# A quarter of the transposed adjacency kept in HBM, and small work moved from VectorE to GpSimd

### What is the reference?

```python
h = maximum(layernorm(x), 0)
msg = h @ W + B
sens = exp(-(1/adj - 1)**2 / (2 * 0.5**2))
x = x + where(adj < 1, sens, 0) @ msg                 # layer 1
h = maximum(layernorm(x), 0)
h = relu(adj @ h @ gcn_w + gcn_b)                     # layer 2
h = layernorm(h) * ln_g + ln_b
x = x + mamba(h)      # conv, silu, softplus, scan over the 8192 rows with 16 states
```

### Which lines change?

Chunks 3, 7, 11 and 15 of each group are transposed in layer 1 without the mask. VectorE copies them from PSUM to a buffer in SBUF, from which the mask is taken and which is stored in HBM (64 MB in all); layer 2 loads these chunks from there, does not transpose them, and has no ScalarE copy for them. In softplus two of VectorE's three correction operations go to GpSimd. In layer 1 the norm of a finished group, all but its statistics, goes to GpSimd. VectorE masks one chunk ahead.

```diff
+KEEP = 4
+RAWS = K // KEEP
+def raw(k):
+    return k % KEEP == KEEP - 1
...
 # layer 1, GpSimd: what VectorE had
+        def norm_group(g):
+            o = own * g + POOL_VARIANCE - 1 + NEWTON
+            for r in range(RB):
+                ins = nc.gpsimd.tensor_scalar(rows[:, r, :], x1[:, r, :], mean[:, r:r + 1], root[:, r:r + 1],
+                                              ALU.subtract, ALU.mult)
+            chain(ins, o + 1)
+            nc.gpsimd.tensor_scalar(h2[:, RB * g:RB * (g + 1), :], rows, 0.0, None, ALU.max).then_inc(h2_ready, 1)
+        for g in range(G):
+            variance(g)
+            newton(g)
+            norm_group(g)
...
 # layer 1, ScalarE
         def logarithm(g, k):
             c = K * g + k
+            if raw(k):
+                act.wait_ge(raw_masked, raw_no(g, k) + 1)
+                e = edge[:, k % EDGES, :]
+                nc.scalar.activation(e, e, ACT.Ln, bias=TINY).then_inc(ln_done, 2)
+                return
...
         with act.Fori(1, G) as g:
             for k in range(K):
+                if raw(k):
+                    weigh(g, k - 2)
                 logarithm(g, k)
-                weigh(g, k - 2)
+                if not raw(k):
+                    weigh(g, k - 2)
                 reciprocal(g, k)
...
 # layer 1, VectorE
+        def mask_raw(g, k):
+            c, n = K * g + k, raw_no(g, k)
+            q = k // KEEP
+            after(dve, raw_kept[q % 2], 16 * (RAWS // 2 * g + q // 2))
+            for s in range(2):
+                dve.wait_ge(turned, 2 * c + s + 1)
+                nc.vector.tensor_copy(stage[:, q % 2, s * 2 * BANK:(s + 1) * 2 * BANK], slot_of(g, k, s)
+                                      ).then_inc(copied, 1)
+            after(dve, mm_done, c - EDGES + 1)
+            dve.wait_ge(copied, 2 * n + 2)
+            a = stage[:, q % 2]
+            nc.vector.scalar_tensor_tensor(out=edge[:, k % EDGES, :], in0=a, scalar=1.0, in1=a, op0=ALU.is_lt,
+                                           op1=ALU.mult).then_inc(raw_masked, 1)
...
+        def group(g):
             for k in range(K):
-                mask(g, k)
+                if k % KEEP in (0, 1):
+                    masks_ahead(g, k)
                 if k == LAG + 1:
                     take_y(g - 1)
                 exponent(g, k - 2)
+                if k % KEEP == 2:
+                    masks_ahead(g, k)
+                if raw(k):
+                    mask_raw(g, k)
                 if k == LAG + 3:
                     add_x(g - 1)
-                if k == LAG + 4:
-                    variance(g - 1)
-                if k == LAG + 6:
-                    newton(g - 1)
-                if k == LAG + 7:
-                    norm_group(g - 1)
...
 # layer 1, TensorE: an unmasked chunk's first half has PSUM banks of its own
+    turn_ps = [ps[:, 0:2 * BANK], ps[:, 2 * BANK:4 * BANK], ps[:, 6 * BANK:8 * BANK]]
+            if raw(k):
+                pe.wait_ge(adj_here[k % SLOTS], 16 * (K // SLOTS * g + k // SLOTS + 1))
...
 # layer 2, transfers: a stored chunk's slot comes free with its product
+                    elif raw(k):
+                        sp.wait_ge(mm_done, K * g + k - SLOTS + 1)
...
+                    if raw(k):
+                        sp.dma_start(kept_rows, rows_turned[g, k // KEEP]).then_inc(adj_here[k % SLOTS], 16)
...
 # layer 2, TensorE
-                    if product_in(g):
+                    if product_in(g) and not raw(k):
                         turn(g, k, b)
...
 # layer 2, softplus, GpSimd
+                if k == 14 and prep_in(g):
+                    pool.wait_ge(low_ready, g)
+                    nc.gpsimd.tensor_tensor(low[:, :, :], sig[:, :, :], low[:, :, :], ALU.subtract
+                                            ).then_inc(low_diff, 1)
+                if k == 15 and prep_in(g):
+                    pool.wait_ge(low_diff, g)
+                    pool.wait_ge(soft_ready, g)
+                    nc.gpsimd.tensor_tensor(low[:, :, :], low[:, :, :], zr[:, :, :], ALU.add).then_inc(soft_sum, 1)
...
 # layer 2, softplus, VectorE
-            if (k, last) == (15, False):
-                dve.wait_ge(soft_ready, g)
-                chain(nc.vector.tensor_scalar(low[:, :, :], sig[:, :, :], 1.0, 1.0, ALU.add, ALU.subtract), o + 1)
-                chain(nc.vector.tensor_tensor(low[:, :, :], sig[:, :, :], low[:, :, :], ALU.subtract), o + 2)
-                chain(nc.vector.tensor_tensor(low[:, :, :], low[:, :, :], zr[:, :, :], ALU.add), o + 3)
+            if (k, last) == (14, False):
+                dve.wait_ge(soft_exp, g)
+                nc.vector.tensor_scalar(low[:, :, :], sig[:, :, :], 1.0, 1.0, ALU.add, ALU.subtract
+                                        ).then_inc(low_ready, 1)
+            if (k, last) == (15, True):
+                dve.wait_ge(soft_sum, g)
                 after(dve, da_ready, H * K * (g - 2))
                 nc.vector.scalar_tensor_tensor(out=dt[:, 1 - par], in0=conv[:, :, :], scalar=0.0,
                                                in1=low[:, :, :], op0=ALU.max, op1=ALU.add).then_inc(dt_ready, 1)
-            if (k, last) == (15, True):
                 dve.wait_ge(dt_ready, g)
```

More of the change, by code:

```diff
@@ L55, with raw_no, plain_no @@
 LN_EXP = "natural_log_exp_and_others"
+KEEP = 4
+RAWS = K // KEEP
+def raw(k):
+    return k % KEEP == KEEP - 1
+def raw_no(g, k):
+    return RAWS * g + k // KEEP
+def plain_no(g, k):
+    return (K - RAWS) * g + (KEEP - 1) * (k // KEEP) + k % KEEP
 def after(eng, sem, count):
@@ L91, with pool_variance_steps, pool_newton_steps @@
 VARIANCE = 7
+def pool_variance_steps(nc, stats, mean, var, diff):
+    return [
+        lambda: nc.gpsimd.tensor_tensor(mean, stats[:, :, 1], stats[:, :, 4], ALU.add),
+        lambda: nc.gpsimd.tensor_tensor(diff, stats[:, :, 1], stats[:, :, 4], ALU.subtract),
+        lambda: nc.gpsimd.tensor_tensor(var, stats[:, :, 2], stats[:, :, 5], ALU.add),
+        lambda: nc.gpsimd.tensor_scalar(mean, mean, 0.5, None, ALU.mult),
+        lambda: nc.gpsimd.tensor_scalar(diff, diff, 0.5, None, ALU.mult),
+        lambda: nc.gpsimd.tensor_tensor(diff, diff, diff, ALU.mult),
+        lambda: nc.gpsimd.tensor_scalar(var, var, 1.0 / D, EPS, ALU.mult, ALU.add),
+        lambda: nc.gpsimd.tensor_tensor(var, var, diff, ALU.add),
+    ]
+POOL_VARIANCE = 8
+def pool_newton_steps(nc, root, var, work):
+    return [
+        lambda: nc.gpsimd.tensor_tensor(work, root, root, ALU.mult),
+        lambda: nc.gpsimd.tensor_tensor(work, work, var, ALU.mult),
+        lambda: nc.gpsimd.tensor_scalar(work, work, -0.5, 1.5, ALU.mult, ALU.add),
+        lambda: nc.gpsimd.tensor_tensor(root, root, work, ALU.mult),
+    ]
 def newton_steps(nc, root, var, work):
@@ L104, with layer1 @@
 NEWTON = 4
-def layer1(nc, ctx, sem, x, adj, w0, b0, out, h2, adj_slot, ident, p, done):
+def layer1(nc, ctx, sem, x, adj, w0, b0, out, h2, adj_slot, ident, p, done, rows_turned):
     adj_v = adj.rearrange("(g r p) c -> g p r c", r=RB, p=P)
@@ L119, in layer1 @@
     edge = sb("edge", [P, EDGES, JB * GR])
+    stage = sb("stage", [P, 2, JB * GR])
     w0_sb = sb("w0_sb", [D, D])
@@ L137, in layer1 @@
     ps = ctx.enter_context(nc.psum_tensor("ps_layer1", [P, 8 * BANK], F32))
-    turn_ps = ps[:, 0:4 * BANK].rearrange("p (s c) -> p s c", s=2)
+    turn_ps = [ps[:, 0:2 * BANK], ps[:, 2 * BANK:4 * BANK], ps[:, 6 * BANK:8 * BANK]]
     acc = ps[:, 4 * BANK:5 * BANK]
@@ L158, in layer1 @@
     masked = sem("masked")
+    copied = sem("copied")
+    raw_masked = sem("raw_masked")
+    raw_kept = [done["raw_kept0"], done["raw_kept1"]]
     turned = done["turned"]
@@ L174, in layer1, with slot_of @@
     h2_ready = done["h2_ready"]
-    own = VARIANCE + NEWTON + 1
+    own = POOL_VARIANCE - 1 + NEWTON + 1
+    gstats_ready = sem("gstats_ready")
+    p_own = sem("p_own")
+    def slot_of(g, k, s):
+        own_banks = raw(k) and s == 0 and not (isinstance(g, int) and g == 0 and k < K - 1)
+        return turn_ps[2 if own_banks else s]
     def sync(sp):
@@ L188, in fetch_rows, with keep_raw @@
             sp.dma_start(x_in, x_v[g]).then_inc(xg_here, 16)
+        def keep_raw(g, q):
+            n = RAWS * g + q
+            sp.wait_ge(copied, 2 * n + 2)
+            sp.dma_start(rows_turned[g, q], stage[:, q % 2]).then_inc(raw_kept[q % 2], 16)
         def keep_rows(g):
@@ L206, in sync @@
                 p["load"](sp)
+            if k in (8, 12):
+                keep_raw(0, (k - 8) // 4)
         sp.wait_ge(msg_ps, K // 2)
@@ L215, in sync @@
                     keep_rows(g - 1)
+                if k in (0, 4):
+                    keep_raw(g - 1, 2 + k // 4)
+                if k in (8, 12):
+                    keep_raw(g, (k - 8) // 4)
         fetch_rows(G - 1)
+        keep_raw(G - 1, 2)
+        keep_raw(G - 1, 3)
     def keep_last_rows(sp):
@@ L240, in gpsimd, with variance, newton @@
             nc.gpsimd.tensor_tensor(v, v, wide(root0), ALU.mult).then_inc(normed, 1)
+        chain = Chain(pool, p_own)
```

(143 more changed lines are left out.)

### What does the profiler show before the change?

The page is one execution under the profiler, slowest core; times in us unless marked ns, Lnnn a source line. Parts: engine busy times, 40 slices in busy tenths (PEclk is TensorE's granted clock), DMA queues, the critical chain, the costliest instruction groups (busy, mean ns, idle before and its releaser), DMA issues.

```text
span 3249.3 us, 42552 instructions
## 1 busy us (share of the span) xinstructions
PE 3057.6 (94%) x13504; PEld 1827.7 (56%) x13504; DVE 2776.2 (85%) x2520; ACT 2504.0 (77%) x2956; POOL 796.3 (25%) x600
## 2 busy tenths in 40 slices
PE   4999999999999999999999999999999999999865
PEld 4665555555555655555655555655556555565422
DVE  7988888888888888870169999999999999999987
ACT  5899999999999999993466666667666676666642
POOL 3400000000000000000024444444444444444444
PEclk9999999999999999999999999999999999999978
DMA  7576666666667666665576766667776777667522
GB/s 223 162 207 191 197 197 196 192 199 189 201 195 208 194 197 200 195 179 163 177 247 250 269 254 249 249 241 277 260 248 248 257 267 262 246 242 264 204 90 83
DMA packets 329551, 696.18 MB, mean 214 GB/s; under 512 B 13865, under 2 KB 48178, under 8 KB 313010
## 3 DMA queue, kind: packets, MB, share of 16 engines
q1 hardware_dynamic: 329394, 694.28, 65.2%
HBM read 684.79 MB, written 9.44 MB: 214 GB/s over the span
## 4 chain that ended last, share of the span: by engine, by line
PE 33%; issue 29%; ACT 16%; POOL 12%; DVE 8%; SPq 1%; DMA 1%; ACTq 0%; POOLq 0%; DVEq 0%
PE ps_layer L470 14%; POOL y L783 10%; ACT edge L275 7%; ACT edge L269 7%; PE ps_layer L1123 6%; PE ps_layer L458 6%; PE ps_layer L1109 4%; DVE hs L1057 3%; ACT edge L261 1%; DVE adj_slot L337 1%; PE ps_layer L1158 1%; POOL whole L794 1%; PE ps_layer L1166 1%; DMA adj_slot<-in_adj_dram 1%; SPq L182 0%
## 5 line engine op out<-in xcount | busy, mean ns | idle before, releaser
L470 PE MATMUL ps_layer<-edge,msg 128*128 128x512 f32 x2048 | 939.7, 603 | 34.7 <-DVE yt L349 33.3
L1123 PE MATMUL ps_layer<-whole,h 128*128 128x512 f32 x2048 | 968.7, 596 | 0.0
L946 ACT ACTIVATE whole<-ps_layer 128x512 f32<-128x512 f32 x1024 | 555.9, 594 | 533.9 <-PE ps_layer L1109 533.0
L343 DVE SCALAR_TENSOR_TENSOR edge<-edge 128x2048 f32<-128x2048 f32 x256 | 600.0, 2344 | 156.0 <-ACT edge L275 155.9
L783 POOL TENSOR_TENSOR y<-y,hc 128x1024 f32<-128x1024 f32 x224 | 528.2, 2358 | 780.2 <-DVE hc L1066 779.9
L1057 DVE TENSOR_TENSOR_SCAN hs<-da,state,ps_layer 128x512 f32<-128x512 f32 x512 | 626.1, 1264 | 52.6 <-ACT da L930 44.2
L1109 PEld LDWEIGHTS ps_layer<-ident,adj_slot 128*128 128x128 f32 x4096 | 480.4, 142 | 279.8 <-issue 257.9
L470 PEld LDWEIGHTS ps_layer<-edge,msg 128*128 128x128 f32 x2048 | 376.3, 194 | 420.3 <-issue 418.7
L337 DVE SCALAR_TENSOR_TENSOR adj_slot<-adj_slot 128x2048 f32<-128x2048 f32 x256 | 588.4, 2298 | 17.4 <-DMA adj_slot<-in_adj_dram 16.2
L458 PEld LDWEIGHTS ps_layer<-ident,adj_slot 128*128 128x128 f32 x4096 | 468.0, 143 | 176.0 <-issue 86.3
L1109 PE MATMUL ps_layer<-ident,adj_slot 128*128 128x128 f32 x4096 | 543.9, 277 | 11.3 <-issue 7.6
(11 more groups left out here) (93 smaller groups left out, 1369.4 us busy)
## 6 DMA issues: line engine op xcount, KB each, us to landing
adj_slot<-in_adj_dram SPq DMA_DIRECT2D x512, 1024.0 KB, 5.8
bc_sb<-bc_rows SPq DMA_DIRECT2D x128, 1024.0 KB, 6.4
x_both<-in_x_dram SPq DMA_DIRECT2D x16, 256.0 KB, 6.3
out_dram<-x_both SPq DMA_DIRECT2D x16, 256.0 KB, 6.1
og<-out_dram SPq DMA_DIRECT2D x16, 256.0 KB, 7.0
out_dram<-og SPq DMA_DIRECT2D x16, 256.0 KB, 11.9
bc_rows<-xp SPq DMA_DIRECT2D x16, 64.0 KB, 2.2
b_bc<-in_L_gnn_B_dram SPq DMA_DIRECT2D x1, 512.0 KB, 15.9
```

The costliest lines, as they stand in the source:

```text
L343: nc.vector.scalar_tensor_tensor(out=e, in0=e, scalar=2.0, in1=e, op0=ALU.subtract, op1=ALU.mult).then_inc(expo_done, 1)
L470: ins = nc.tensor.matmul(acc, msg[:, j, :], edge[:, k % EDGES, b * GR:(b + 1) * GR], start=(j == 0), stop=(j == N // P - 1))
L946: nc.scalar.activation(whole[:, k % 2, b, :], bank(b % 2), ACT.Identity).then_inc(kept, 1)
L1123: ins = nc.tensor.matmul(acc, h2[:, j, :], whole[:, k % 2, b, :], start=first, stop=last)
```

### How long did it take before?

| | |
|---|---|
| median of 3 runs (range) | 3257.53 us (3257.5 to 3262.78) |
| the profiled execution, its span | 3251.05 us, 3249.3 us |
| busy TensorE, VectorE, ScalarE, GpSimd | 94%, 85%, 77%, 25% of the span |
| chain that ended last | PE 33%, issue 29%, ACT 16%, POOL 12%, DVE 8% |
| granted clock of TensorE, mean | 0.976 |
| HBM read, written | 684.79 MB, 9.44 MB |

### What was expected?

ScalarE was taken to bound layer 1, TensorE layer 2, with VectorE becoming layer 2's limit after the change. Layer 2's 77 us and two times 7 us made about -91 us, layer 1 cost perhaps 5 us: 3172 us, between 3130 and 3225.

### Faster or slower?

The kernel now needs 3.2% more time.

The changed kernel takes 3362.23 us (median of four runs, 3358.88 to 3366.87), the kernel before 3257.69 us on the same chip: a ratio of 1.0318, with a 95% interval of 1.03 to 1.0336. It is 104.5 us slower. The forecast was 3172 us.

What follows compares the result with a forecast made beforehand.

Steps and rivals of the forecast that it cites:

- Layer 1 was said to stay as it was, within 5 us: Layer 1: ScalarE's work is unchanged, VectorE's copies fit its idle time, short ScalarE stalls cost perhaps 5 us in all.
- The strongest way to a slower kernel: Layer 1: copies stand in ScalarE's chain, 2.5 us for each of 64 chunks, 160 us, about 3325 us; slower had 0.10.
- 91 us from layer 2: Layer 2: fewer transposes and less softplus work on VectorE shorten it by about 91 us in sum.
- The 14 us of the two groups ahead of the scan: Layer 2's two groups before the scan: TensorE is alone in front, so each gives the full 7 us.
- TensorE leads and VectorE follows: Layer 2: TensorE, busy 1260.25 of 1300 us, sets the pace; VectorE, busy 1226.55, follows closely.
- 5.5 us a group: Layer 2's 14 groups with product and scan: VectorE becomes the limit, so 5.5 us each instead of 7, 77 us.
- GpSimd was said to take the softplus operations in time: Layer 2: GpSimd, busy 594.38 of 1300 us, takes the moved operations in time.
- the price of a copy: Layer 1: a VectorE copy of 1,024 columns out of PSUM takes about 1.25 us, 10 us a group.
- the DMA share: Layer 1: writing 64 MB raises the DMA share from 0.66 to about 0.83, which holds.
- 7 us of relief on TensorE: Layer 2: four chunks a group read back already turned save TensorE 1.74 us each, 7.0 us a group.

### Why was the prediction wrong?

**Layer 1 was said to stay as it was, within 5 us; it lost 149 us. This is the main cause of the slower kernel.** The forecast compared VectorE's new work, 10 us of copies a group, with its idle time of 10.5 us a group, and concluded that it fits. The size was right: a copy takes 1.22 us, and VectorE does fit. What failed is the step from "fits on average" to "costs almost nothing". VectorE's program puts the two copies and the mask of the unmasked chunk 7, and the mask of chunk 9, ahead of the copy that empties the accumulator for the next group, and TensorE stands still for it for 6.9 us a group, for 2.3 us before. ScalarE, which sets the pace of layer 1, then ran dry for 5.4 us behind TensorE, and waited 2.4 us more for the mask of chunk 11, since TensorE was late; before, it waited 0.5 us a group. That is 7.3 of the 7.9 us by which a whole group became longer (87.9 to 95.8 us), and the groups behind the first make 112 of the 149 us. It was shown both ways: with that one copy moved ahead of chunk 7's work, and all else of the change kept, the kernel took 3256.55 us for 3362; with only that copy moved behind two more operations in the kernel before, it took 3353.7 us for 3260.

**The strongest way to a slower kernel was named as the copies standing in ScalarE's chain at every unmasked chunk, 160 us.** It gave 3325 us, and that 3362 us came out near it is luck: it counted on 91 us from layer 2, of which 39 came, and the mechanism is another. ScalarE loses its time behind one late copy at the change of the group; with that copy moved it waits 0.4 us at most for an unmasked chunk.

**The first group was not looked at; it lost 37 us.** Some 6 us of them are the first of the long waits for the copy. For the rest, masks one chunk ahead make VectorE, which takes its work in order, stop for chunks that have not landed. Up to 205 us it waited 40.3 us for chunks (longest 16.7), for 16.2 us before; before and after (us in total, times, longest):

```profile
DVE adj_slot L337 <- DMA adj_slot<-in_adj_dram: 16.2, 3, 9.1
```

```profile
DVE adj_slot L445 <- DMA adj_slot<-in_adj_dram: 40.3, 5, 16.7
```

Moving the copy left 30.5 us of this loss in place. No run took the early masks away, so this share rests on the traces and its cause is not shown.

**Layer 2 was said to win 91 us; it won 39.** The 14 us of the two groups ahead of the scan came as 12. The step that failed is "TensorE leads and VectorE follows", with 5.5 us a group; a group became 1.5 us shorter. VectorE's busy time of 94.3 us in a group of 100 was read as 5.7 us of slack, of which, with the softplus operations gone too, only 2 to 3 us were to stay. But only 3.3 us a group were waits for another engine (43.1 us in 13 groups of the kernel before); most of the rest is gaps between its own operations. With the transposes and their copies left out and nothing else changed, a group fell from 101.0 to 100.0 us only, and the kernel from 3258 to 3224 us. VectorE alone is not the limit either: with two of its softplus operations left out instead, a group took 100.2 us and the kernel 3239 us, and with both left out 98.4 and 3201 us. Part of the relief goes into a wait of VectorE once in two groups, at the turn of layer 2's loop, whose body holds two groups: 1.1 us in the kernel before, 2.6 to 3.9 in the changed one, 6.4 to 7.2 with both left out. What ends this wait stays open.

**GpSimd was said to take the softplus operations in time, by its busy time.** It has the time, but VectorE pays for it: the operation that follows takes 2.95 us beside GpSimd's addition, for 1.23 us before. With softplus put back on VectorE the kernel took 3259.28 us for 3256.55: the hand-over is worth nothing.

**Where the forecast was right:** the price of a copy (1.22 us, 1.25 forecast), the DMA share (0.82 with the wait removed, 0.83 forecast), and that layer 1 bears the copies and stores: with the wait removed a whole group takes 88.5 us for 87.9. With that copy moved ahead the change is a draw, 3256.55 us for 3260.47 us (ratio 0.9989, 0.9978 to 1.0): in the traces the first group takes 30 us, layer 1's other groups 10 us, and layer 2 gives some 35.

### What carries over to other kernels?

When work moves to an engine, write down its program order around the place where a buffer changes hands (here the one accumulator bank, once a group), and add up what now stands ahead of the instruction that frees it; the average idle time says nothing of it. Put such a freeing instruction ahead of work that depends on the same producer: here it cost one moved line and was worth 106 us. And before a relief of one engine is counted, read the second engine's idle time by who ended it: with VectorE waiting 3.3 us a group for other engines, 7 us of relief on TensorE could not come through.

### What did the runs show of the hardware?

**GpSimd and VectorE held each other up, in both directions.** In layer 1 GpSimd's operations on 4 elements a partition took 2.1 to 2.3 us where VectorE's masks and edge operations ran back to back, and about 0.2 us in between; in layer 2 VectorE's last softplus operation, with two inputs in SBUF, took 2.94 us when it started during GpSimd's addition, and 1.23 us in the kernel before. In the timeline of the changed kernel (GpSimd, then VectorE):

```profile
1011.42 2.30 POOL L131 TENSOR_TENSOR work<-root 128x4 f32<-128x4 f32 x1 [8.85 <-ACT root L345]
...
1016.28 0.20 POOL L134 TENSOR_TENSOR root<-root,work 128x4 f32<-128x4 f32 x1
```

```profile
1011.37 2.29 DVE L445 SCALAR_TENSOR_TENSOR adj_slot<-adj_slot 128x2048 f32<-128x2048 f32 x1
```

GpSimd's 2.30 us end 0.06 us after VectorE's operation. The Trainium skill, page "SBUF — State Buffer", section "Who interferes with whom", says that a VectorE instruction with two SBUF inputs contends with a GpSimd instruction that reads SBUF, and that one of them is blocked; by that rule, the trace agrees, with 2.30 us for 0.20 us.

**TensorE was slower behind its wait.** In the changed kernel the eight instructions of the product behind a 6.89 us wait took 5.37 us, those of other products 3.60; the granted clock in that stretch was 0.68, a mean between the levels of 1.2 and 2.4 GHz, and 1.00 behind it. In the kernel before 11 of the 15 such products took 5.3 to 5.4 us, behind a wait of 2.30 us, and four 3.67; after, all 15 took 5.3 to 6.6. So this is a small part of the difference, 0.6 us a group. Behind 7.72 us, in the kernel before with that copy moved later, one took 6.19 us. The Trainium skill, page "TensorE: Matmul & The Clock Gate", section "Part 1: The HAM clock gate", says that the clock follows how busy TensorE has lately been; the trace agrees, with 0.68 behind a wait.
